# The 257th key of three cross attentions multiplied in once per tile of four batches, and an earlier place for an addition into X in the 8-head attention

### What is the reference?

```python
# cross attention (L2; the other two differ in the mask and in biases)
Q = split_heads(norm(x) @ wq + bq)         # 128 batches, 16 heads, 32 queries, 8
K = split_heads(ctx @ wk + bk)             # 257 keys
V = split_heads(ctx @ wv + bv)
attn = softmax(Q @ K.T / sqrt(8) + log_w)  # over the 257 keys
x = x + merge_heads(attn @ V) @ wo + bo
# self attention (L1_attn)
sim = q @ k.T * 64 ** -0.5 + bias          # 32 x 32 per batch and head, causal
x = x + merge_heads(softmax(sim) @ v) @ Wo + bo
```

### Which lines change?

In `xattn` the transfer, the transpose, the copy and the product of the 257th key in each batch go. GpSimd instead spreads that key's four columns of probabilities over an identity, 128 x 128 per batch, into `PB` (double buffered by tile). Once per tile TensorE sums `PB` over heads with four products by a constant `of_head`, 32 output rows each, into bank 7; VectorE multiplies the result by the key's values, a column of `VL` per batch, and adds it into `oT` in four operations of 128 x 32. The product with the values (L1748 before) now starts its own accumulation. In `attn8` the addition into X moves ahead of the wait for the exponential.

```diff
                             m = mx[:, q, :]
                             st_.link(dve.tensor_reduce(m, eg, AX.X, ALU.max))
                             dve.tensor_tensor(eg, eg, m.unsqueeze(2).to_broadcast([P, 8, S]), ALU.subtract).then_inc(centred.sem, 1)
+                        if ok(u):
+                            dve.wait_ge(*y_psum(u + 1))
+                            xt_ = X[:, bass.ds(u, 1), :]
+                            dve.tensor_tensor(xt_, xt_, B[1][:, 0:P].unsqueeze(1), ALU.add).then_inc(x_added.sem, 1)
+                        if ok(t):
                             dve.wait_ge(*exp_ready(t + 1))
                             st_.link(dve.tensor_reduce(m, eg, AX.X, ALU.add))
                             st_.link(dve.reciprocal(m, m))
                             st_.link(dve.tensor_tensor(eg, eg, m.unsqueeze(2).to_broadcast([P, 8, S]), ALU.mult))
                             dve.transpose(pt[:, q].rearrange("p h s -> p (h s)"), e[:, q].rearrange("p h s -> p (h s)"))\
                                 .then_inc(pT_ready.sem, 1)
-                        if ok(u):
-                            dve.wait_ge(*y_psum(u + 1))
-                            xt_ = X[:, bass.ds(u, 1), :]
-                            dve.tensor_tensor(xt_, xt_, B[1][:, 0:P].unsqueeze(1), ALU.add).then_inc(x_added.sem, 1)
                     run(dve, stages, 1, st_, 10)
                     st_.close()
 
...
-                vl = sb2("vl", [P, 8, P])
-                clast, vlm = sb2("clast", [P, NB]), sb2("vlm", [P, 4 * 160])
+                clast, VL = sb2("clast", [P, NB]), sb2("VL", [P, NB])
+                PB = sb2("PB", [P, 2, 4, 4, S])
+                bor = sb2("bor", [P, P])
...
-                    def load_last(b, j8):
-
-                        sp.wait_ge(*av_psum(b - 7))
-                        sp.dma_start(vl[28:P:33, j8, :], T["last_v"][bass.ds(b, 1), :].rearrange("b (g c) -> (b g) c", g=4))\
-                            .then_inc(vl_loaded[j8].sem, 16)
...
-                    sp.wait_ge(*last_ready(1))
-                    sp.dma_start(T["last_v"], vlm[:, 0:4 * P]).then_inc(last_stored.sem, 16)
-                    sp.wait_ge(*last_stored(1))
-                    sp.wait_ge(*vl_zeroed(1))
...
-                            load_last(i * U + r_, r_)
...
-                    pool.memset(vl[:], 0.0).then_inc(vl_zeroed.sem, 1)
...
+                        b, j, tq = x - 3, (r_ - 3) % 4, (r_ - 3) % 8 // 4
+                        if ok(b):
+                            pool.wait_ge(*p_ready(b + 1))
+                            if j == 0:
+                                pool.wait_ge(*pl_psum((b // 4 if isinstance(b, int) else i * (U // 4) + (r_ - 3) // 4) - 1))
+                            pool.tensor_tensor(PB[:, tq, :, j, :], sx[:, j, :, KEYS - 1:KEYS].to_broadcast([P, 4, S]),
+                                               const("eye32").unsqueeze(1).to_broadcast([P, 4, S]), ALU.mult)\
+                                .then_inc(pb_ready.sem, 1)
...
                 def _(pe):
 
                     pe.wait_ge(*last_loaded(1))
-                    pe.matmul(B[7][:, 0:P], clast[:], w(name + "_v"), start=True, stop=True)
+                    pe.matmul(B[7][:, 0:NB], w(name + "_v"), clast[:], start=True, stop=True)
                     pe.matmul(B[7][:, P:2 * P], ones_row, r(name + "_bo"), start=True, stop=True).then_inc(last_psum.sem, 1)
                     pe.wait_ge(*last_ready(1))
 
...
                                 ins = pe.transpose(B[6][:, h * P:(h + 1) * P], sx[:, j, h, 0:P], ident)
                             ins.then_inc(pT_psum.sem, 1)
 
-                            pe.wait_ge(*pl_ready(b))
+                            pe.wait_ge(*pl_ready((x - 6) // 4 if isinstance(x, int) else i * (U // 4) + (r_ - 6) // 4))
                             pe.wait_ge(*x_added((x - 7) // 4 if isinstance(x, int) else i * (U // 4) + (r_ - 7) // 4))
                             for h in range(4):
                                 ins = pe.transpose(B[7][:, h * P:(h + 1) * P], sx[:, j, h, P:2 * P], ident)
...
                         if ok(b):
                             pe.wait_ge(*pT2_ready(b + 1))
                         if r_ % 4 == 2 and ok(x - 10):
-                            pe.wait_ge(*o_ready(x - 6))
+                            pe.wait_ge(*pl_ready((x - 10) // 4 + 1 if isinstance(x, int) else i * (U // 4) + (r_ - 10) // 4 + 1))
                             if not ok(b):
-                                pe.wait_ge(*pl_ready(N))
+                                pe.wait_ge(*pT2_ready(N))
                             pe.matmul(B[7][:, P:2 * P], oT[:], w(name + "_o"), start=True, stop=True).then_inc(y_psum.sem, 1)
-                        if ok(b):
-                            pe.transpose(B[7][:, 0:P], sx[:, j].rearrange("p h k -> p (h k)")[:, 32:1056:8], ident).then_inc(pl_psum.sem, 1)
+                        if r_ % 4 == 1 and ok(x - 9):
+                            tl, tq = (x - 9) // 4 if isinstance(x, int) else i * (U // 4) + (r_ - 9) // 4, (r_ - 9) % 8 // 4
+                            pe.wait_ge(*pb_ready(4 * (tl + 1)))
+                            if not ok(b):
+                                pe.wait_ge(*pT2_ready(N))
+                                pe.wait_ge(*x_added(tl))
+                            for g in range(4):
+                                ins = pe.matmul(B[7][32 * g:32 * g + 32, 0:P], const("of_head"), PB[:, tq, g].rearrange("p b s -> p (b s)"),
+                                                start=True, stop=True, tile_position=(0, 32 * g), skip_group_check=True)
+                            ins.then_inc(pl_psum.sem, 1)
                         b, q, j8 = x - 5, (r_ - 5) % 2, (r_ - 5) % 8
                         if ok(b):
 
                             pe.wait_ge(*pT_ready(b + 2 if not isinstance(b, int) else min(b + 2, N)))
-                            pe.wait_ge(*pl_ready(b + 1))
-                            pe.wait_ge(*vl_loaded[j8]((b // 8 if isinstance(b, int) else i + (r_ - 5) // 8) + 1))
+                            pe.wait_ge(*pT2_ready(b + 1))
                             pe.wait_ge(*a_ready(b))
-                            pe.matmul(B[6][:, 0:P], vl[:, j8, :], pl[:, q, :], start=True, stop=True)
                             for c in range(2):
                                 for h in range(4):
                                     ins = pe.matmul(B[6][32 * h:32 * h + 32, 0:P], vs[:, j8, c * P + 32 * h:c * P + 32 * h + 32],
-                                                    pt[:, q, c, h * P:(h + 1) * P], start=False, stop=(c == 1),
+                                                    pt[:, q, c, h * P:(h + 1) * P], start=(c == 0), stop=(c == 1),
                                                     tile_position=(0, 32 * h), skip_group_check=True)
                             ins.then_inc(av_psum.sem, 1)
                         b, q = x - 1, (r_ - 1) % 2
...
                 @block.vector
                 def _(dve):
                     st_ = Steps(dve, sig, "dve_step")
-                    st_.link(dve.memset(vlm[:], 0.0))
                     dve.wait_ge(*last_psum(1))
-                    st_.count(dve.tensor_copy(vlm[:].rearrange("p (g e) -> p g e", g=4)[:, :, 0:S],
-                                              B[7][:, 0:P].rearrange("p (g c) -> p g c", g=4)))
-                    st_.link(dve.tensor_copy(oT[:], B[7][:, P:2 * P]))
-                    st_.link(dve.tensor_tensor(X[:], X[:], oT[:].unsqueeze(1).to_broadcast([P, TILES, P]), ALU.add))
+                    st_.count(dve.tensor_copy(VL[:], B[7][:, 0:NB]))
+                    st_.link(dve.tensor_copy(bor[:], B[7][:, P:2 * P]))
+                    st_.link(dve.tensor_tensor(X[:], X[:], bor[:].unsqueeze(1).to_broadcast([P, TILES, P]), ALU.add))
                     dve.sem_inc(last_ready.sem, 1)
                     if name == "x1":
                         dve.wait_ge(*row_loaded(4))
...
                         b, j = x - 2, (r_ - 2) % 4
                         if ok(b):
 
-                            dve.wait_ge(*pl_psum(b - 3))
+                            dve.wait_ge(*pT2_psum(b - 3))
+                            dve.wait_ge(*pb_ready(b - 3))
                             reduce(b, j, (0, 1))
                         b, q = x - 4, r_ % 2
                         if ok(b):
...
                                 dve.wait_ge(*kv_psum(b + 1))
                                 dve.wait_ge(*av_psum(b - 7))
                                 dve.tensor_copy(vs[:, r_, :], B[5][:, 0:2 * P]).then_inc(v_ready.sem, 1)
-                        b, q = x - 4, r_ % 2
-                        if ok(b):
-                            dve.wait_ge(*pl_psum(b + 1))
-                            dve.wait_ge(*av_psum(b - 1))
-                            dve.tensor_copy(pl[:, q, :], B[7][:, 0:P]).then_inc(pl_ready.sem, 1)
                         if r_ % 4 == 2 and ok(x - 10):
```

(51 more changed lines are left out.)

### What did one profiled run look like?

The page is one execution under the profiler, slowest core; times in us unless marked ns, Lnnn a source line. Parts: engine busy times, 40 slices in busy tenths (PEclk is TensorE's granted clock), DMA queues, the critical chain, the costliest instruction groups (busy, mean ns, idle before and its releaser), DMA issues. The chain is left out here.

```text
span 3809.9 us, 99474 instructions
## 1 busy us (share of the span) xinstructions
PE 2832.8 (74%) x27568; PEld 2265.5 (59%) x27569; DVE 2441.8 (64%) x8783; ACT 1806.0 (47%) x5569; POOL 1524.8 (40%) x1387
## 2 busy tenths in 40 slices
PE   5963477649999888657999981257749999978662
PEld 3742466627777677635777760256637777757552
DVE  4964711168888845556888876561148888869614
ACT  2441033337777632325777766203327777744211
POOL 2610055526665500003555540015525555536161
PEclk9975589869999989878999995559979999989665
DMA  2003044321111100201232310214434444400122
GB/s 80 1 0 105 29 116 116 100 73 36 35 36 35 27 1 0 81 25 48 70 70 69 69 37 0 53 31 119 113 89 109 104 104 103 104 5 1 34 84 68
DMA packets 213244, 226.85 MB, mean 60 GB/s; under 512 B 31235, under 2 KB 180739, under 8 KB 212452
## 3 DMA queue, kind: packets, MB, share of 16 engines
q1 hardware_dynamic: 200452, 199.44, 19.4%
q0 software_dynamic: 12672, 25.98, 2.7%
HBM read 202.77 MB, written 22.55 MB: 59 GB/s over the span
## 5 line engine op out<-in xcount | busy, mean ns | idle before, releaser
L1690 POOL TENSOR_TENSOR sx<-sx,rs 128x1028 f32<-128x1028 f32 x384 | 732.2, 1907 | 589.7 <-DVE rs L1821 589.7
L1769 ACT ACTIVATE sx<-sx,nm 128x257 f32<-128x257 f32 x1536 | 770.7, 505 | 346.1 <-DVE nm L1815 346.0
L1815 DVE CUSTOM_DVE_ANT_0 sx<-bank,rows 128x257 f32<-128x257 f32 x1024 | 392.9, 422 | 79.0 <-PE bank L1759 76.7
L1442 ACT ACTIVATE hT<-bank,B 128x128 f32<-128x128 f32 x714 | 205.9, 368 | 432.1 <-PE bank L1410 263.3
L247 POOL TENSOR_TENSOR rstd<-var,nhalf 128x16 f32<-128x16 f32 x24 | 69.7, 2906 | 819.9 <-DVE var L264 819.9
L1468 DVE TENSOR_TENSOR yb<-bank,b2s 128x128 f32<-128x128 f32 x159 | 46.4, 292 | 427.7 <-remote 233.8
L1769 ACT ACTIVATION_READ_ACCUMULATOR sx<-sx,nm 128x1 f32 x1536 | 290.0, 189 | 0.0
L1759 PE MATMUL bank<-kT,qb 32*128 32x257 f32 x3072 | 276.5, 429 | 2.9 <-DVE nm L1815 2.9
L1423 PE MATMUL bank<-W,hT 128*128 x1428 | 234.7, 312 | 48.5 <-ACT hT L1442 33.6
L1831 DVE COPY pt<-bank 128x512 f32<-128x512 f32 x384 | 263.6, 686 | 4.7 <-PE bank L1710 4.6
L1710 PE MATMUL bank<-C,sx 128*128 128x128 f32 x1536 | 251.8, 286 | 3.4 <-DVE a L1864 3.4
(11 more groups left out here) (394 smaller groups left out, 6239.5 us busy)
## 6 DMA issues: line engine op xcount, KB each, us to landing
ct<-in_ctxT SPq DMA_DIRECT2D x384, 128.5 KB
W<-in_L_w SPq DMA_DIRECT2D x159, 256.0 KB
rows<-rows_x SPq DMA_DIRECT2D x256, 128.5 KB
keep<-rows_keep SPq DMA_DIRECT2D x128, 128.5 KB
yg<-copy_outs SPq DMA_DIRECT2D x40, 256.0 KB
token_rows<-XN SPq DMA_DIRECT2D x24, 256.0 KB, 2.4
vl<-last_v SPq DMA_DIRECT2D x384, 2.0 KB
W<-in_L_w SPq DMA_DIRECT2D x39, 128.0 KB
```

The source lines that it names most:

```text
L1690: pool.tensor_tensor(sx[:, j, :, 0:KEYS], sx[:, j, :, 0:KEYS], rs[:, j, :].unsqueeze(2).to_broadcast([P, 4, KEYS]), ALU.mult).then_inc(p_r ...
L1769: ins = act.activation(sx[:, j, h, 0:KEYS], sx[:, j, h, 0:KEYS], ACT.Exp, bias=nm[:, j, h:h + 1], scale=-1.0, accum_out=sm[:, j, h:h + 1])
L1815: dve.tensor_tensor_reduce(sx[:, j, h, 0:KEYS], B[h][:, 0:KEYS], add, -1.0, 3.0e38, ALU.add, ALU.min, nm[:, j, h:h + 1]).then_inc(s_summed ...
```

### How fast was the old version?

| what | before |
|---|---|
| time, median of 3 (lowest to highest) | 3808.21 us (3807.17 to 3813.02) |
| profiled execution, its own time | 3811.79 us |
| its span | 3809.9 us |
| granted TensorE clock, mean | 0.855 |
| busy: TensorE matmul / VectorE / ScalarE / GpSimd | 2832.8 / 2441.8 / 1806.0 / 1524.8 us |
| GpSimd: normalising (L1690), mean of 384 | 1907 ns |
| GpSimd: spreading Q over heads (L1683), mean of 384 | 401 ns |
| ScalarE: exponential (L1769), mean of 1536 | 505 ns |

### Did it help?

The edit saved 3.1% of the run time.

| what | before | after |
|---|---|---|
| time, median of 8 runs each | 3808.35 us | 3691.81 us (3679.81 to 3694.97) |
| ratio of after to before | | 0.9688, 95% interval 0.9676 to 0.9700 |
| profiled execution, its own time | 3811.79 us | 3689.12 us |
| its span | 3809.9 us | 3687.2 us |

What follows compares the result with a forecast made beforehand. TensorE was taken to bound the cross attentions, with VectorE the limit after the change. From 3808 us, 100 us there and 37 us in the 8-head attention were subtracted, giving 3671 us, range 3630 to 3715 us.

Steps and rivals of the forecast that it cites:

- TensorE sets the pace of the cross attentions: Cross attentions before the change: TensorE is busy 298.6 of 300 us and so sets 3.82 us per batch.
- VectorE then becomes the limit, near 3.35 us per batch: Cross attentions after: TensorE's bound falls to about 3.3 us, leaving VectorE the limit near 3.35 us per batch.
- The multiply-adds stretch one stage in four, and the others cannot make it up: Cross attentions: VectorE's four multiply-adds per tile, 0.2 to 0.25 us each, lengthen one stage, not entirely made up elsewhere.
- 0.27 us x 384 = 100 us in the cross attentions: Cross attentions: a batch falls from 3.82 to 3.55 us, about 100 us less over 384 batches.
- The start of the step: Cross attentions: the time per batch before the change, taken as 3.82 us.
- 1.15 us x 32 = 37 us in the 8-head attention: 8-head attention: moving the addition into X lets the key projection run earlier, about 37 us less over 32 tiles.
- The prediction's own floor of 6.0 us: 8-head attention: TensorE's own work per tile, 6.0 us, towards which the 7.35 us per tile falls.
- The sum: Whole kernel: 3808 - 100 - 37 = 3671 us.
- The way to the other side: Cross attentions: multiply-adds holding VectorE and bank 7 cost 1.5 us more per tile, ending near 3915 us; slower: chance 0.04.
- GpSimd's operation fits: Cross attentions: GpSimd, busy 178 of 300 us, has room for its added operation.
- The transfers off the path: Cross attentions: the 2 KB transfers are off the path; no size was given.

### Why was the prediction right, and which terms were off?

The measured outcome, 116.5 us less, has two causes. In the cross attentions TensorE was the limit and lost work in each of the 384 batches: with the transpose and the product of the 257th key alone left out of the kernel before, it took 3697.0 instead of 3813.3 us. VectorE's four multiply-adds per tile took part of that back: with one instead of four the changed kernel took 3648.2 instead of 3691.8 us. In the traces the three cross attentions lost 114.0 us with TensorE's part and 25.5 us more with VectorE's copy, and the new way of handling the key takes 59.7 us back, 40.3 of them for three of the four multiply-adds. In the 8-head attention TensorE no longer waits for the addition into X: that move alone took the kernel before from 3813.3 to 3767.8 us.

- **TensorE sets the pace of the cross attentions** (the prediction read this from 298.6 us busy of 300): right. Leaving out VectorE's copy, 66 us of work, changed nothing (ratio 1.0007), while leaving out TensorE's part, its transpose and product of the 257th key, gave 116 us. The four products that came back take 0.24 us from their start to that of the next product (1204.65 to 1204.89 us in one tile of the kernel after; estimated 0.3 to 0.4 us). The Trainium skill, in "Perfetto Trace Analysis", section "Identifying the Most-Contended Engine", warns that a share of busy matrix time is no good measure of how near TensorE is to its peak; as a sign of which engine sets the pace, that share agreed here with the experiment on the kernel before; on the kernel after, with 94.5% beside VectorE's 92.1%, it settled nothing.
- **VectorE then becomes the limit, near 3.35 us per batch**: half right. With TensorE's part of the key gone, VectorE is 94.9% busy and its copy, worth nothing before, is worth 23 to 27 us. But a copy that holds VectorE 0.16 to 0.25 us in each of 384 batches would have been worth 60 to 95 us had VectorE been the limit alone. What counted was how long it kept TensorE waiting: without the copy TensorE's idle time before its transposes into bank 6, which wait for VectorE to read that bank, fell from 30.2 to 9.6 us, 20.6 of the 25.5 us by which the cross attentions then shrank. With no work for the key left on TensorE or VectorE a batch still takes 1303.9 / 381 = 3.42 us, with TensorE 95.0% and VectorE 92.4% busy, so a floor of 3.35 us was reached by none of these kernels. Of the 10.0 us in 200 that TensorE's products then stand idle, 3.5 are for ScalarE's copy and 6.5 for nothing that the profile shows; what makes up these was not taken apart.
- **The multiply-adds stretch one stage in four, and the others cannot make it up**: right. With four of them that stage takes 3.95 to 4.09 us, with one 3.57 to 3.62 us, and the other three stages stay as they are; three of the operations cost 0.45 of their 0.48 us per tile. Their size was close: 245 ns each (estimated 200 to 250), 0.73 us for four in a row. The way it happens was told less fully: somewhat over half of the cost reaches TensorE through ScalarE, whose copy out of bank 7 comes later, and the rest through bank 7 itself (23.0 and 17.6 us less waiting of TensorE's weight loads with one operation instead of four).
- **0.27 us x 384 = 100 us in the cross attentions**: the term that was mis-sized. Measured are 0.21 us per batch and 79.8 us. The start of the step, 3.82 us, was right for the stretch that it was read from; over all batches, with the faster first ones and a first cross attention that is faster as a whole (477.5 against 483 us), it is 3.79. The end was put at 3.55 us and is 3.58. That it came so close is partly luck: the floor of 3.35 was too low, and the 0.2 us per batch added to it for the stretched stage was too much, since three of the four operations cost 40.3 / 381 = 0.11 us per batch, by estimate 0.14 us for all four.
- **1.15 us x 32 = 37 us in the 8-head attention**: mechanism right, size low. A tile went from 7.30 to 5.94 us, down to TensorE's own work (97.6 of 100 us busy), 42 us by the stretch and 45.4 us by the run of the move alone. The prediction's own floor of 6.0 us, taken whole from its 7.35, would have given 1.35 us x 32 = 43 us; it gave no reason for taking less.
- **The sum**, 3671 us, came out 21 us under the measured 3691.8: 20 us too much in the cross attentions and 5 to 8 us too little in the other term, which offset one another in part. The other 6 us are no term of the sum: the two profiled executions, from which the stretches are read, lie 122.7 us apart and the medians 116.5 us.
- **The way to the other side**, next transposes held up at bank 7 by the multiply-adds: the wait exists, and it is a good part of what they cost, but the profile after puts 17.3 us in all on it, 0.18 us per tile, against the 1.5 us that it needed to.
- **GpSimd's operation fits**: 406 ns each, and its own idle time before the next normalising fell from 589.7 to 371.6 us, so it stayed off the path. **The transfers off the path** was not tested by itself; the kernels that left the key out kept them, and the profile before puts no wait of the product that read them down to a transfer.

The groups of the page after that these points rest on (busy, mean ns of one | idle before, releaser):

```profile
L1680 POOL TENSOR_TENSOR sx<-sx,rs 128x1028 f32<-128x1028 f32 x384 | 732.0, 1906 | 371.6 <-DVE rs L1815 371.6
L1673 POOL TENSOR_TENSOR PB<-sx,C 128x128 f32<-128x128 f32 x384 | 156.1, 406 | 0.7
L1854 DVE SCALAR_TENSOR_TENSOR a<-bank,V,C 128x128 f32<-128x128 f32 x384 | 132.1, 344 | 4.3 <-PE bank L1744 4.2
L1865 DVE SCALAR_TENSOR_TENSOR oT<-bank,VL,oT 128x32 f32<-128x32 f32 x384 | 70.5, 245 | 1.0 <-issue 0.2
L1706 PEld LDWEIGHTS bank<-C,sx 128*128 128x128 f32 x1536 | 175.4, 141 | 17.6 <-DVE oT L1865 17.3
L1091 PE MATMUL bank<-XNT,W 128*128 (+1 forms) x256 | 34.4, 278 | 0.0
```

In the last row the 39.4 us of idle time that the key projection of the 8-head attention had before have become 0.0.

### What carries over to other kernels?

Work taken from the engine that sets a stage's pace is worth what the next limit allows: here 0.59 us freed per batch gave 0.30 us with the other engines' work as it was, and 0.21 us after the new work that replaced it. Count the replacement on the engine that gets it, and follow what it holds up from there: three operations of 0.16 us each, once in four batches, cost 40 to 46 us, because they kept TensorE from a bank and ScalarE from its copy, on an engine that was itself only 92% busy. Where one engine adds back a result from a PSUM bank that another waits to fill, put the addition into a wait that the first engine has anyway.

### What was not expected of the hardware?

- The same 128 x 128 copy on VectorE was worth 0 us (3814.9 against 3813.3 us) while TensorE was the limit and 23 to 27 us (3669.9 against 3697.0 us) after TensorE had been freed, though the work is the same.
- A multiply-add of 128 x 32 takes 245 ns and a similar operation (add, then multiply) four times as wide 344 ns, so by these two rows most of the narrow one does not depend on its width: 99 ns for 96 columns. The Trainium skill, in "VectorE: DVE Perf Modes", section "The TRN2 errata — SBUF-src ops pay a fixed extra latency per instruction", gives a VectorE operation from PSUM to SBUF 120 cycles and one more per column at 0.96 GHz, as an estimate 158 and 258 ns here. The difference of 100 ns agrees with the 99 ns measured; the two rows are 86 to 87 ns longer than that, while in a row the narrow ones follow one another every 0.16 us. Whether one wide operation in place of the four would bring the time back was not tried.
